# First-layer messages of a graph network stored as 128 partly summed columns, with node sums 128 rows wide

### Which function is being tuned?

```python
h = relu(edge_feat @ W1 + b1)
w_000, w_011, w_101, w_110 = (h @ W2 + b2).reshape(e, 4, 8, 8)   # by edge
s_e, v_e = s[src], v[src]                                       # rows of the source node
m0 = ALPHA * (einsum('ei,eio->eo', s_e * sh0, w_000) + C110 * einsum('eim,em,eio->eo', v_e, sh1, w_110))
m1 = ALPHA * (einsum('ei,em,eio->eom', s_e, sh1, w_011) + einsum('eim,eio->eom', v_e * sh0, w_101))
out0 = segment_sum(m0, dst);  out1 = segment_sum(m1.reshape(e, 24), dst)
# x = x + (out0, out1) + self terms; then h = relu(layernorm(x)); x = x + (1+eps)*h + segment_sum(h[src], dst)
```

### What was edited?

The message of an edge goes from 32 to 128 columns. For the three vector components the eight products of an output are no longer reduced to one sum: the upper four are added to the lower four (one tensor_tensor of 768 outputs per partition), which leaves 96 columns. The term of `w_011` is still reduced by 8 (512 inputs), multiplied by the spherical components and written to 24 columns of its own, so that the former add of the two terms is gone. The 8 scalar columns are as before. The message buffers move to an unused part of `h_split`; `acc_sb` gets 128 rows, the window matmul 128 weight columns, the window add 128 partitions. The turn to node-major multiplies with a 128 x 32 matrix of zeros and ones (`turn_messages`) that adds up the 5 columns of each vector output.

```diff
+HALVED = MUL // 2
+        turn_messages = sb("turn_messages", [P, D])
-        msg = [in_keys(TILES, D) for j in range(2)]
+        msg = [h_split[:, :, :].rearrange("p s d -> p (s d)").bitcast(F32)[:, j * GROUP:(j + 1) * GROUP]
+               .rearrange("p (t d) -> p t d", d=P) for j in range(2)]
-        sums = in_keys(TILES, 4, MUL)
-        p_sh = in_keys(TILES, 3, MUL)
+        sums_b = in_keys(TILES, MUL)
-        rows_of = [slice(0, D), slice(0, SPLIT)]
-        acc_sb = sb("acc_sb", [SPLIT, NODES + WIN])
+        rows_of = [slice(0, P), slice(0, SPLIT)]
+        acc_sb = sb("acc_sb", [P, NODES + WIN])
-            pool.memset(acc[0], 0.0).then_inc(s_rezero, 1)
+            pool.memset(acc[1], 0.0).then_inc(s_rezero, 1)
-                turn = identity[rows_of[0], rows_of[0]] if k == 0 else stack_identity[:, :]
+                turn = turn_messages[:, :] if k == 0 else stack_identity[:, :]
+            dve.tensor_reduce(turn_messages[:, 0:3 * MUL],
+                              identity[:, 0:(HALVED + 1) * 3 * MUL].rearrange("p (r n) -> p n r", n=3 * MUL),
+                              AX.X, ALU.add).then_inc(s_stack, 1)
+            dve.tensor_copy(turn_messages[:, 3 * MUL:], identity[:, P - MUL:]).then_inc(s_stack, 1)
...
-                        dve.wait_ge(s_sum_bc, g)
+                        dve.wait_ge(s_sum_bc, 2 * g)
...
-                    dve.wait_ge(s_p_sh, g)
...
-                dve.tensor_reduce(sums[:, :, :, :].rearrange("p t c o -> p (t c o)"),
-                                  products_bc.rearrange("p (n i) -> p n i", i=MUL),
-                                  AX.X, ALU.add).then_inc(s_sum_bc, 1)
+                by_output = products_bc.rearrange("p (t c o i) -> p t c o i", t=TILES, c=4, i=MUL)
+                halves = [by_output[:, :, 0:3, :, r * HALVED:(r + 1) * HALVED]
+                          .rearrange("p t c o r -> p t (c o) r") for r in range(2)]
+                dve.tensor_tensor(out_m[:, :, 0:HALVED * 3 * MUL].rearrange("p t (r n) -> p t n r", r=HALVED),
+                                  halves[0], halves[1], ALU.add).then_inc(s_sum_bc, 1)
+                dve.tensor_reduce(sums_b[:, :, :], by_output[:, :, 3, :, :], AX.X, ALU.add)\
+                   .then_inc(s_sum_bc, 1)
                 dve.wait_ge(s_prod, 2 * (g + 1))
-                dve.tensor_reduce(out_m[:, :, 3 * MUL:],
+                dve.tensor_reduce(out_m[:, :, P - MUL:],
                                   products_a.rearrange("p (t o i) -> p t o i", o=MUL, i=2 * MUL),
                                   AX.X, ALU.add).then_inc(s_sum_a, 1)
...
-                dve.wait_ge(s_sum_bc, g + 1)
+                dve.wait_ge(s_sum_bc, 2 * (g + 1))
+                dve.wait_ge(s_sum_a, g + 1)
                 dve.tensor_tensor(
-                    p_sh[:, :, :, :], sums[:, :, 3:4, :].broadcast_to([P, TILES, 3, MUL]),
+                    out_m[:, :, HALVED * 3 * MUL:P - MUL].rearrange("p t (m o) -> p t m o", m=3),
+                    sums_b[:, :, :].unsqueeze(2).broadcast_to([P, TILES, 3, MUL]),
                     s[:, :, 1:4].unsqueeze(3).broadcast_to([P, TILES, 3, MUL]), ALU.mult)\
-                   .then_inc(s_p_sh, 1)
+                   .then_inc(s_msg, 1)
                 if add is not None:
                     add()
-                dve.wait_ge(s_p_sh, g + 1)
-                dve.wait_ge(s_sum_a, g + 1)
-                dve.tensor_tensor(
-                    out_m[:, :, 0:3 * MUL].rearrange("p t (m o) -> p t m o", m=3),
-                    sums[:, :, 0:3, :], p_sh[:, :, :, :], ALU.add).then_inc(s_msg, 1)
```

More of the change, by code:

```diff
@@ L271, in build @@
         s_sum_a = sem("s_sum_a")
-        s_p_sh = sem("s_p_sh")
         s_msg = sem("s_msg")
```

### What did one profiled run look like?

How to read it: one execution, slowest core, us unless ns; L and a number is a source line. 1 busy time by engine, 2 the same in 40 slices (tenths; PEclk the granted TensorE clock), 3 DMA queues, 4 the chain that set the end, 5 groups by cost and what they waited for, 6 DMA issues and landing times.

```text
span 3354.3 us, 77646 instructions
## 1 busy us (share of the span) xinstructions
PE 2608.7 (78%) x21047; PEld 1959.6 (58%) x21048; DVE 2609.9 (78%) x5245; ACT 2078.1 (62%) x4551; POOL 2462.8 (73%) x2495
## 2 busy tenths in 40 slices
PE   5777777777777777777777777588888888888889
PEld 4555555555555555555555557366666666666668
DVE  7888888888888888888888887767777777767762
ACT  4666666666666666666666662467777777767762
POOL 7777777777777777777777776577777777777771
PEclk9999999999999999999999996699999999999996
DMA  3111111111111111111111110111111111111110
GB/s 96 28 27 28 29 27 27 27 29 27 27 27 27 29 27 27 28 28 29 27 27 28 29 27 16 32 21 21 20 20 20 21 20 20 21 20 21 21 20 24
DMA packets 195324, 89.83 MB, mean 27 GB/s; under 512 B 128399, under 2 KB 192752, under 8 KB 194800
## 3 DMA queue, kind: packets, MB, share of 16 engines
q0 software_dynamic: 78400, 47.52, 9.7%
q1 hardware_dynamic: 116754, 40.76, 5.0%
HBM read 82.44 MB, written 5.63 MB: 26 GB/s over the span
## 4 chain that ended last, share of the span: by engine, by line
POOL 28%; issue 27%; DVE 14%; DMA 12%; PE 11%; ACT 3%; DVEq 2%; POOLq 2%; ACTq 1%; SPq 0%
POOL z_split L425 18%; POOL z_split L511 10%; DMA z_split<-table,idx_last 6%; DMA z_split<-table,idx 6%; DVE space_edges L1089 5%; PE win_bank L690 4%; DVE space_edges L1082 3%; ACT space_keys L597 2%; PE banks L702 2%; PE last_bank L799 2%; PE banks L827 2%; DVE space_edges L1074 1%; POOLq L489 1%; DVEq L1037 1%; DVEq L995 1%
## 5 line engine op out<-in xcount | busy, mean ns | idle before, releaser
L425 POOL DMA_INDIRECT z_split<-table,idx x1568 | 1498.7, 956 | 506.4 <-issue 472.7
L511 POOL DMA_INDIRECT z_split<-table,idx x784 | 788.6, 1006 | 258.4 <-issue 226.2
L757 PE MATMUL banks<-w_sb,space_edges 128*128 128x256 f32 x3136 | 758.0, 394 | 265.7 <-DVE space_edges L1089 262.8
L757 PEld LDWEIGHTS banks<-w_sb,space_edges 128*128 128x128 f32 x3136 | 573.5, 192 | 424.4 <-ACT space_edges L574 175.5
L597 ACT ACTIVATE space_keys<-z_split,sh 128x24 f32<-128x24 f32 x1568 | 343.0, 301 | 747.0 <-DMA z_split<-table,idx 747.0
L827 PE MATMUL banks<-space_keys,is_part 128*128 128x462 bf16 x2058 | 536.3, 371 | 43.6 <-DVE space_keys L1228 29.3
L690 PE MATMUL win_bank<-onehot,space_keys 128*32 128x128 f32 x3136 | 380.3, 275 | 234.3 <-issue 222.8
L644 ACT ACTIVATE space_nodes<-banks 128x1386 bf16<-128x1386 f32 (+1 forms) x343 | 411.5, 1224 | 173.2 <-PE banks L827 168.1
L644 ACT ACTIVATE space_edges<-banks 128x1386 bf16<-128x1386 f32 (+1 forms) x343 | 409.5, 1223 | 173.5 <-PE banks L827 168.5
L690 PEld LDWEIGHTS win_bank<-onehot,space_keys 128*32 128x32 f32 x3136 | 327.5, 110 | 322.6 <-issue 322.1
L582 ACT ACTIVATE space_edges<-neg_iota,neg_loc 128x128 f32<-128x128 f32 x1568 | 477.5, 392 | 0.4 <-DVE fallback_rows L986 0.4
(11 more groups left out here) (147 smaller groups left out, 2575.9 us busy)
## 6 DMA issues: line engine op xcount, KB each, us to landing
z_split<-table,idx POOLq DMA_INDIRECT x2352
space_keys<-in_edge_t SPq DMA_DIRECT2D x196, 128.0 KB, 2.1
idx<-in_src SPq DMA_DIRECT2D x294, 4.0 KB
sh<-in_sh SPq DMA_DIRECT2D x196, 16.0 KB
table<-h_split SPq DMA_DIRECT2D x6, 384.0 KB, 2.3
x_nm<-in_x SPq DMA_DIRECT2D x1, 1568.0 KB, 6.9
table<-space_nodes SPq DMA_DIRECT2D x1, 1568.0 KB, 5.1
idx_last<-in_src_last SPq DMA_DIRECT2D x98, 0.5 KB
```

The costliest lines, as they stand in the source:

```text
L425: pool.indirect_dma_start(out=z[j][:, t, :], out_offset=None, in_=table_dram, in_offset=bass.IndirectOffsetOnAxis(ap=idx[j][:, t:t + 1], a ...
L511: pool.indirect_dma_start(out=z_split[u][:, t, :], out_offset=None, in_=table_2, in_offset=bass.IndirectOffsetOnAxis(ap=idx[u][:, t:t + 1] ...
L757: mm = pe.matmul(w_ps[q][:, t, :], hid[q][:, t * P:(t + 1) * P], w2_sb[:, :], start=True, stop=True)
```

### What were the times without the change?

| | |
|---|---|
| time, median of 3 runs | 3364.67 us (3355.2 to 3367.03) |
| span of the profiled execution | 3354.3 us |
| busy PE (TensorE matmuls) | 2608.7 us, 78% |
| busy PEld (TensorE weight loads) | 1959.6 us, 58% |
| busy DVE (VectorE) | 2609.9 us, 78% |
| busy ACT (ScalarE) | 2078.1 us, 62% |
| busy POOL (GpSimd) | 2462.8 us, 73% |
| first layer's gathers issued (start of the first to start of the last) | 31.9 to 2034.0 us |

### What was expected?

GpSimd's issue of gathers was taken to bound the first layer, with VectorE's saving off the path and TensorE's added work fitting its idle time; 0 to 10 us gained gave about 3361 us, range 3342 to 3382.

### What happened to the run time?

Slower: a run takes 3.6% more time than it did.

The changed kernel took 3483.53 us, median of six runs, against 3358.16 us for six of the kernel before: 1.0357 times as long, 95% interval 1.0327 to 1.0387. The profiled executions have spans of 3463.5 and 3354.3 us, 109.2 us apart.

A forecast was written before the change was run, and what follows sets the result against it.

The forecast's parts named there:

- GpSimd sets the pace: First layer's 196 groups: issuing 1,568 gathers, 1498.7 us plus 506.4 us of gaps, takes 2005 us, 10.2 us a group.
- VectorE's part is off the path: First layer: VectorE's saving, up to 196 us, only lengthens its waits; only 33.7 us of GpSimd's gaps could shrink.
- The price of the add: VectorE, each group: the new 768-output add takes about 0.95 us; VectorE saves 0.7 to 1.0 us a group in all.
- The slower way that was named: TensorE window sums: unhidden weight loads add 1.9 us a group against 1.36 us slack, about 3460 us; slower's chance 0.14.
- the 1.2 us before the window sums: TensorE, each group: idle time that, with 1.36 us before the weights matmuls, lets an added microsecond fit.
- the turn would cost the same: TensorE's turn: cost unchanged by more rows, as 32 and 96 rows took 425 and 430 ns a matmul.

### Why was the prediction wrong?

The main cause: the change put a two-input add, both inputs in SBUF, on VectorE in every group, and a GpSimd gather that starts while that add runs is held until the add is nearly over. GpSimd sets the pace of the first layer, so its time is lost in full. The gathers' busy time rose from 1498.7 to 1605.3 us, 106.6 of the 109.2 us that the span grew. With that add alone replaced by a reduction over pairs, all else as in the changed kernel, the gathers took 1496.7 us and the kernel 0.9984 times the time before (0.9965 to 1.0002).

The forecast was practically no change, 3361 us; the kernel took 3483.53 us, 1.0357 times the time before (1.0327 to 1.0387).

- **That GpSimd sets the pace, at 10.2 us a group: right.** When the gathers grew by 107 us, the kernel grew by 109 us. And with the same add stored in order, VectorE was 170.2 us less busy than before the change, yet the kernel was no faster for it: it took 54.7 us more, with 61.4 us more of gathers.
- **That VectorE's part is off the path, so that only the 33.7 us of GpSimd's gaps that something else ended could change: wrong, and this step sank the forecast.** It treated a gather's 956 ns as a constant. The gaps did stay (506.4 and 505.4 us), but the gathers did not: the 216 that started during the add took 117.8 us more than the median. VectorE's work was off the path by its waits, and on it by what it keeps GpSimd from doing. The trace of before had the sign of it in small: gathers that started during a group's first multiply or its last add, of 192 elements each and with both inputs in SBUF, were longer by 0.07 us on average, 13.8 us in all, while those that started during the reduction of 2,048 were not. The Trainium skill ("SBUF — State Buffer", Who interferes with whom) says that a VectorE instruction with two SBUF inputs contends with a GpSimd instruction that reads SBUF, as its second input comes through a read interface that the two share, and that `tensor_reduce` on this chip never contends. By the same page of the Trainium skill (Summary: rules for kernel authors) the second of the two to issue is blocked until the first finishes. The traces agree where the add comes first: a gather, which reads its row numbers from SBUF, took 2.05 us when begun 0.18 us into the add, and a reduction of 1,536 elements in the add's place held none back, though 316 gathers started during it. They do not agree the other way round: 83 adds started while a gather ran, and they took 1.52 us in the median like the others, while none of these gathers took over 0.96 us. That the shared interface is what a held gather waits for is the Trainium skill's account; the runs show only which VectorE instruction holds it.
- **The price of the add, 0.95 us by a multiply of 768 elements: too low.** It took 1.52 us, because it stores part by part, each element 96 bytes from the next in its inner order; with its output stored in order it took 0.95 us. So VectorE saved 0.41 us a group (80.8 us over 196) and not 0.7 to 1.0. This also made the main loss larger: with the add at 0.95 us the kernel took 3423.23 us, 1.0166 times the time before (1.0136 to 1.0196), so about half of the loss came with the add at the length that was forecast, and half with its extra length.
- **The slower way that was named, wider weight loads that make TensorE the pace at 3460 us: near in time, but not what happened.** A group's window matmuls (8 tiles, two records each) took 2.05 us with 128 weight columns where those with 32 took 1.93, not 1.9 us more. The sum for this way also counted only the 1.36 us of TensorE's idle time before the weights matmuls as slack, and left out the 1.2 us before the window sums. With the window sums narrowed back to 32 columns and the add kept, the kernel took 3487.51 us, as slow as the changed one.
- **TensorE's lower clock, 0.93 against 0.99 of full speed from 300 to 1900 us, came with the held gathers and did not set the time.** In one group after a held gather TensorE stood idle 2.95 us ahead of the weights matmuls, and these 16 then took 5.38 us instead of the 3.85 of the group before, with a granted clock of 0.70 from 1019.4 to 1025.0 us, that is at the 1.2 GHz level for a part of them. With the gathers free and the sums still 128 wide, the clock was 0.99 again; with the add stored in order it was 0.93 too, at half the loss. GpSimd's gaps, where a wait for TensorE would show, did not grow. That the longer idle time is what lowered the clock is a reading of these rows; no run varied it by itself.
- **That the turn would cost the same: right.** Its matmuls over 128 rows took 430 ns in the median, where those over 32 rows took 425.

Left open: why it is about one group in two whose gather starts well inside the add (105 such gathers of over 1.4 us, in 196 groups). It is no random hit, as 90 of the 105 are the sixth of a group's eight gathers. The gathers start every 1.25 us, and VectorE starts on a group when its rows have landed; how that time sets the place of the add among the gathers was not varied.

### What carries over to other kernels?

Where GpSimd's gathers set the pace, price a VectorE instruction by its kind too, not only by its length: here 1.79 us of one-input reduction cost nothing, and 0.95 us of two-input add from SBUF cost 55 us over 196 groups, while the 0.95 us multiplies with one input in PSUM held no gather. Before calling an engine's work off the path, look in the trace at the durations of the pacing instructions that start while each of its instructions runs; a median that stands still can hide a tail. And a copied price needs the same access pattern, for stores as well as loads.

### What did the runs show of the hardware that was not expected?

- The long gathers during the add all ended 0.69 to 0.73 us after the add did, whenever they had started; with the shorter add it was 0.81 to 0.83 us. So a held gather resumes near the end of the add, with most of its 0.94 us still to run.
- An add of 768 fp32 elements in SBUF took 1.52 us with its output scattered at 96 bytes and 0.95 us with it in order.
- Weight loads of 128 columns in place of 32 were recorded at 192 ns against 110, and yet 16 matmuls of 128 columns took only 2.05 us against 1.93: the longer loads lie beside the matmuls before them.
